# Edge loop of a graph-attention layer: one-hot turned and target scores fetched by bfloat16 matmuls

## The chip, the core and the metric

The kernel runs on one core of one Trainium2 chip. The metric is the device time of one execution in microseconds (us), the median of three runs. Engines are named as in the profile: PE is TensorE's matmuls and PEld its weight loads, DVE is VectorE, ACT is ScalarE, POOL is GpSimd, SP is SyncE; POOL and SP issue the transfers that matter here.

## The reference, cut to what matters

A graph-attention layer on 6250 nodes and 200000 edges (sorted by target), and after it a mixture of eight experts, which the change leaves alone. The part at hand:

```python
proj = (x @ Wp.T).reshape(-1, H, FO)              # H = 8 heads, FO = 32
scores_src = jnp.sum(proj * a_src, axis=-1)
scores_trg = jnp.sum(proj * a_trg, axis=-1)
s = scores_src[src] + scores_trg[trg]
s = jax.nn.leaky_relu(s, negative_slope=0.2)
s = s - jnp.max(s)
exp_s = jnp.exp(s)
denom = jax.ops.segment_sum(exp_s, trg, num_segments=N)
attn = exp_s / (denom[trg] + 1e-16)
weighted = proj[src] * attn[:, :, None]
out = jax.ops.segment_sum(weighted, trg, num_segments=N)
```

## The kernel before, in words

The phases follow each other: tables of the edges, a phase over the nodes that writes a row per node to memory (`table`: 256 projected values, 8 source scores, 8 target scores), the edge loop (`edge_phase`), routing, the experts, and a last sum. The change is in the edge loop.

The loop takes edges 128 at a time, four such groups to a set (`SET = 4`), two sets to a step, four sets (`K = 4`) to one turn of the loop; 98 turns make 392 sets. Sets have buffers of their own, numbered k = 0 to 3, and a step q has the sets 2q and 2q + 1. All targets of a step lie in one window of 128 nodes.

For a set each engine does this, in an order written out by hand:

- POOL gathers the rows of the source nodes by four indirect transfers (L555) into `rows[k]`, once the last use of that buffer has been weighed (`weigh_done`).
- DVE builds the one-hot matrix of edge against node in the window (`compare`, L625), 128 x 512 numbers, two sets ahead.
- PE turns that one-hot by four matmuls with an identity (`turn`, L574) into `turn_bank`, and ACT copies it to SBUF (`onehot_t`, L714).
- PE multiplies the turned one-hot with the window's target scores `st_w` (`target_scores`, L582): 9 columns, eight scores and a column of ones, which marks edges that have a node in this window. The result is `z`.
- DVE adds the gathered source scores and `z` (`add`, L634), applies the leaky slope (L637); ACT takes the exponential twice (L718 to PSUM as the factor, L720 as the row's last 8 columns); DVE multiplies the gathered rows with the factor (`weigh`, L643).
- PE sums over edges: one-hot times weighed rows, 264 columns, accumulated in PSUM over the two sets of a step (`sums`, L592). DVE adds the result to the window's rows from memory (`accumulate`, L659), and keeps a running maximum (`largest`, L650, L654).
- SP loads the scores of the window two steps on (`load_scores`, L746), stores the accumulated rows (L752) and loads the next ones (L749).

PE's order within a turn is, for u = 0 to 3: turn of set u + 2, sums of set u, target scores of set u + 2. DVE's is: add, weigh, compare for u + 2, and then accumulate (even u) or largest (odd u). ACT's is: exponentials of u, indices, copy of the turned one-hot of u + 2. The one-hot is declared as float32r for the turn and read as float32 by the sums; the turned one-hot and `st_w` are float32. An fp32 matmul stands as two matmul records and two weight loads in the profile.

## Time and profile before

| what | value |
|---|---|
| runs | 3959.17, 3959.6, 3974.4 us; median 3959.6 |
| profiled execution | 3966.53 us, its span 3964.9 us |
| granted TensorE clock, mean over the span | 0.735 |
| PE busy | 2781.6 us (70%) |
| DVE busy | 1817.0 us (46%) |
| POOL busy | 1748.2 us (44%) |
| ACT busy | 873.9 us (22%) |

The span is the time from the first to the last instruction. An engine's busy time leaves out register, branch, semaphore and transfer-issuing instructions. The ends of matmuls in the profile are modelled. The granted clock is a share of 2.4 GHz. "Releaser" is what ended an engine's idle time, inferred from the signals between engines; "issue" is time in which the engine waited for nothing that the profile shows, and "remote" is a signal without an instruction's end next to it.

### The profile page before, as it was taken

The numbers are of one execution on the slowest core, as the hardware profiler recorded it, in microseconds if no ns is written. First come the engines' busy times: TensorE is split into PE (matmuls) and PEld (weight loads), VectorE is DVE, ScalarE is ACT, GpSimd is POOL, SyncE is SP. The second block draws the span as 40 slices with busy tenths as digits, with TensorE's granted clock in tenths as the row PEclk, the third lists the DMA queues.
The fourth block names the chain that finished last, engine by engine and source line by source line (L and its number), as shares of the span: only waits on it lengthen the run. The fifth ranks groups of instructions, "written<-read, shape, count | busy, mean of one in ns | idle before, by whom it ended". The sixth has DMA issues, their size and how long they took to land. (4 is left out here: it accounts for less than half of the span.)

```text
span 3964.9 us, 52520 instructions
## 1 busy us (share of the span) xinstructions
PE 2781.6 (70%) x14065; PEld 2400.4 (61%) x14066; DVE 1817.0 (46%) x4809; ACT 873.9 (22%) x2715; POOL 1748.2 (44%) x1828
## 2 busy tenths in 40 slices
PE   5757777787777777777768777777303439999991
PEld 4446566665655656666656666656302339999991
DVE  5533333343333334444334434333576546665654
ACT  2211111111111111111111111111101124555540
POOL 0045555655555555556555555555103632221210
PEclk8976776767677776776676767677655559999995
DMA  4333333333333333334333333333332242221216
GB/s 148 114 101 105 108 106 102 108 106 101 107 102 107 105 106 107 108 105 109 105 102 108 103 106 106 106 102 108 95 114 66 67 123 65 68 84 49 65 44 200
DMA packets 256279, 400.63 MB, mean 101 GB/s; under 512 B 76674, under 2 KB 187739, under 8 KB 255625
## 3 DMA queue, kind: packets, MB, share of 16 engines
q0 software_dynamic: 98560, 262.95, 24.2%
q1 hardware_dynamic: 138165, 117.93, 9.7%
q10 hardware_dynamic: 19540, 19.60, 1.5%
q8 instruction: 4, 0.07, 0.0%
q14 instruction: 10, 0.08, 0.0%
HBM read 318.49 MB, written 81.71 MB: 101 GB/s over the span
## 5 line engine op out<-in xcount | busy, mean ns | idle before, releaser
L555 POOL DMA_INDIRECT rows<-proj_table,idx x1568 | 1483.1, 946 | 1320.7 <-DVE weighed L643 576.3
L592 PE MATMUL banks<-weighed,onehot 128*128 128x264 f32 x3136 | 1176.0, 540 | 0.0
L582 PEld LDWEIGHTS banks<-st_w,onehot_t 128*128 128x128 f32 x3152 | 555.6, 256 | 652.2 <-ACT onehot_t L714 489.8
L592 PEld LDWEIGHTS banks<-weighed,onehot 128*128 128x128 f32 x3136 | 820.1, 274 | 174.9
L582 PE MATMUL banks<-st_w,onehot_t 128*128 128x9 f32 x3152 | 539.4, 300 | 529.2 <-ACT onehot_t L714 433.3
L643 DVE TENSOR_TENSOR weighed<-rows,banks 128x1024 f32<-128x1024 f32 x392 | 478.6, 1221 | 543.2 <-ACT banks L718 348.3
L714 ACT COPY onehot_t<-banks 128x512 f32<-128x512 f32 x394 | 230.9, 586 | 2154.2 <-remote 1373.3
L574 PE MATMUL banks<-ident_r,onehot 128*128 128x128 f32 x1576 | 352.7, 362 | 132.4 <-DVE onehot L625 96.2
L634 DVE TENSOR_TENSOR raw_score<-rows,banks 128x32 f32<-128x32 f32 x392 | 72.7, 185 | 763.2 <-remote 550.2
L574 PEld LDWEIGHTS banks<-ident_r,onehot 128*128 128x128 f32 x1576 | 294.0, 262 | 153.2 <-DVE onehot L625 111.9
L1368 POOL DMA_INDIRECT results_by_token<-yrow,goes_to x104 | 108.9, 1047 | 477.8 <-DVE yrow L1316 350.6
L625 DVE SCALAR_TENSOR_TENSOR onehot<-banks,base_tab,dst_tab 128x512 fp32r<-128x512 f32 x394 | 293.5, 745 | 0.0
L1255 ACT ACTIVATE hid<-banks,params 128x256 f32<-128x256 f32 x416 | 197.9, 477 | 266.8 <-PE banks L1211 260.3
L1211 PE MATMUL banks<-f_xth,w1h 128*128 128x256 f32 x832 | 236.2, 284 | 27.4 <-ACT hid L1255 14.4
L1110 POOL DMA_INDIRECT tokens_by_expert<-r_xn,slot x100 | 118.1, 1181 | 278.7 <-issue 233.6
L1304 DVE TENSOR_TENSOR hidl<-hid,hidh 128x256 fp32r<-128x256 f32 x416 | 169.8, 424 | 148.9 <-ACT hidh L1249 134.4
L1211 PE MATMUL banks<-f_xth,w1l 128*128 128x256 f32 x832 | 234.4, 282 | 0.0
L1211 PE MATMUL banks<-f_xtl,w1h 128*128 128x256 f32 x832 | 234.3, 282 | 0.0
L659 DVE TENSOR_TENSOR accbuf<-accbuf,banks 128x264 f32<-128x264 f32 x197 | 83.6, 424 | 238.0 <-remote 193.0
L1211 PEld LDWEIGHTS banks<-f_xth,w1h 128*128 128x128 f32 x832 | 158.4, 190 | 30.9 <-ACT hid L1255 15.9
L1224 PE MATMUL banks<-w2h,hidh 128*128 128x256 f32 x832 | 170.4, 286 | 0.0
L1224 PE MATMUL banks<-w2l,hidh 128*128 128x256 f32 x832 | 166.2, 281 | 0.0
(214 smaller groups left out, 2855.4 us busy)
## 6 DMA issues: line engine op xcount, KB each, us to landing
accbuf<-acc_rows SPq DMA_DIRECT2D x197, 132.0 KB
acc_rows<-accbuf SPq DMA_DIRECT2D x197, 132.0 KB
rows<-proj_table,idx POOLq DMA_INDIRECT x1568
w_raw<-in_L_ffn_W_dram POOLq DMA_DIRECT2D x16, 1024.0 KB
xrow<-tokens_by_expert SPq DMA_DIRECT2D x106, 128.5 KB
c_y<-results_by_token SPq DMA_DIRECT2D x10, 1120.0 KB
proj_table<-trow ACTq DMA_DIRECT2D x50, 132.8 KB
acc_rows<-clear SPq DMA_DIRECT2D x5, 1320.0 KB, 12.9
```

Source lines behind the costliest of these rows:

```text
L555: nc.gpsimd.indirect_dma_start(rows[k][:, i, :], None, table, bass.IndirectOffsetOnAxis(ap=idx[k][:, i:i + 1], axis=0)).then_inc(gathered[ ...
L574: mm = nc.tensor.matmul(turn_bank[:, i * P:(i + 1) * P], onehot[k][:, i, :], m["ident_r"][:], start=True, stop=True)
L582: mm = nc.tensor.matmul(z[k][:, i, :], onehot_t[k % 2][:, i * P:(i + 1) * P], st_w[k // 2][:], start=True, stop=True)
L592: mm = nc.tensor.matmul(acc_bank[k // 2][:, 0:ROW], onehot[k][:, i, :].bitcast(F32), weighed[:, k * SET + i, :], start=(k % 2 == 0 and i = ...
L625: nc.vector.scalar_tensor_tensor(onehot[k][:], node_row.unsqueeze(1).to_broadcast(shape), m["base_tab"][:, bass.ds(2 * it + ahead // 2, 1) ...
L643: nc.vector.tensor_tensor(weighed[:, k * SET:(k + 1) * SET, 0:D].rearrange("p s (h f) -> p s h f", h=H), rows[k][:, :, 0:D].rearrange("p s ...
L714: nc.scalar.copy(onehot_t[k % 2][:], turn_bank[:]).then_inc(turn_copied[k], 1)
L1110: nc.gpsimd.indirect_dma_start(xg, bass.IndirectOffsetOnAxis(ap=slot[u][k][:], axis=0), xn[:, u, k, :], None).then_inc(sent[u], 16)
L1211: mm = nc.tensor.matmul(h_bank[j % HB][:, 0:TOK], w[:, s, k, at], v[:, k, :], start=(k == 0 and n == 0), stop=(k == KD - 1 and n == 2))
L1224: mm = nc.tensor.matmul(y_bank[h][:, 0:D], v[:, j, h * P:(h + 1) * P], w[:, s, j, :], start=(j == 0 and n == 0), stop=(j == JH - 1 and n = ...
L1255: nc.scalar.activation(hid[:, j, :], h_bank[j % HB][:, 0:TOK], ACT.Gelu, bias=params[:, s, B1 + j:B1 + j + 1]).then_inc(h_ready[j % HB], 1)
L1304: nc.vector.tensor_tensor(hidl[:, j, :], hid[:, j, :], hidh[:, j, :].bitcast(F32), ALU.subtract).then_inc(hid_low, 1)
```

## The change

The one-hot becomes a plain float32 tile. The turn reads it as bfloat16: of each float32 one or zero the upper half is the same number in bfloat16, so the view `onehot16` takes every second 16-bit element; the identity is a bfloat16 copy. The turned one-hot is stored in bfloat16. The target scores are split on DVE into three bfloat16 parts, whose sum is the float32 score: a rounded copy, the rounded rest, and the rest of that. `st_w` holds the three parts and the ones, 25 columns in place of 9, and `z` has 25 columns; DVE sums the three parts of `z` (`tensor_reduce`) before it adds the source scores. The sums stay in float32. SP now loads the raw scores into `st_raw` once the split before has read it. At the loop's start SP also clears ten semaphores of the node phase.

```diff
--- before.py
+++ after.py
@@ -48,7 +48,8 @@
 COLS = EC * P * Q
 NO_NODE = 16384
 TROW = ROW + H
-ZC = H + 1
+PARTS = 3
+ZC = PARTS * H + 1
 ACC_TILES = -(-(N + P) // P)
 PASSES = -(-N // P)
 CLEAR_ROWS = 10
@@ -302,6 +303,7 @@
         xt_psum, xt_ready, projected, trow_ready, srow_ready, dve_out = (sems(s) for s in (
             "xt_psum", "xt_ready", "projected", "trow_ready", "srow_ready", "dve_out"))
         trow_stored, srow_stored = sems("trow_stored"), sems("srow_stored")
+        m["spent_by_nodes"] = [*x_loaded, *norm_step, *std_done, *trow_stored, *srow_stored]
         block = ctx.enter_context(nc.Block())
         LOADS = 7
 
@@ -507,23 +509,30 @@
             return [sb(f"{name}{k}", shape, dt) for k in range(n)]
 
         idx, rows = tiles("idx", [P, SET], I32), tiles("rows", [P, SET, TROW])
-        onehot, onehot_t = tiles("onehot", [P, SET, P], F32R), tiles("onehot_t", [P, SET * P], n=2)
+        onehot, onehot_t = tiles("onehot", [P, SET, P]), tiles("onehot_t", [P, SET * P], BF16, n=2)
+        onehot16 = [o[:].bitcast(BF16).rearrange("p s (e half) -> p s e half", half=2)[:, :, :, 1] for o in onehot]
+        ident16 = sb("ident16", [P, P], BF16)
+        target = tiles("target", [P, SET, H])
         raw_score, score = tiles("raw_score", [P, SET, H]), tiles("score", [P, SET, H])
         weighed = sb("weighed", [P, K * SET, ROW])
         masked, runmax = (sb(name, [P, 2, SET, H]) for name in ("masked", "runmax"))
-        st_w, accbuf = tiles("st_w", [P, ZC], n=2), tiles("accbuf", [P, ROW], n=2)
+        st_raw, st_rest = tiles("st_raw", [P, H], n=2), tiles("st_rest", [P, H], n=2)
+        st_w, accbuf = tiles("st_w", [P, ZC], BF16, n=2), tiles("accbuf", [P, ROW], n=2)
         top, peak = sb("edge_top", [P, 1]), sb("peak", [1, 1])
 
         acc_bank, turn_bank = bank[0:2], bank[2]
         z = [b[:, 0:SET * ZC].rearrange("p (s h) -> p s h", s=SET) for b in bank[3:3 + K]]
         z_step = [banks[:, 3 + 2 * q:5 + 2 * q, 0:SET * ZC].rearrange("p k (s h) -> p k s h", s=SET) for q in range(2)]
+        z_parts = [zk[:, :, 0:PARTS * H].rearrange("p s (q h) -> p s h q", q=PARTS) for zk in z]
         factor = [b[:, 256:256 + SET * H].rearrange("p (s h) -> p s h", s=SET) for b in bank[3:3 + K]]
         node_row = bank[7][:, 0:P]
 
         idx_ready, gathered, onehot_ready, turned = (sems(s) for s in ("idx_ready", "gathered", "onehot_ready", "turned"))
         turn_copied, z_ready, scored, factor_ready = (sems(s) for s in ("turn_copied", "z_ready", "scored", "factor_ready"))
         exp_ready, weigh_done, sum_done = (sems(s) for s in ("exp_ready", "weigh_done", "sum_done"))
-        st_loaded, acc_loaded, acc_added = (sems(s, 2) for s in ("st_loaded", "acc_loaded", "acc_added"))
+        st_loaded, st_ready, acc_loaded, acc_added = (sems(s, 2) for s in (
+            "st_loaded", "st_ready", "acc_loaded", "acc_added"))
+        st_step = sem("st_step")
         acc_stored, added, maxed, peak_dve, peak_pe = (sem(s) for s in (
             "acc_stored", "added", "maxed", "peak_dve", "peak_pe"))
         windows_moved, windows_read, forgotten = (sem(s) for s in ("windows_moved", "windows_read", "forgotten"))
@@ -571,13 +580,13 @@
             def turn(k, count):
                 pe.wait_ge(onehot_ready[k], count)
                 for i in range(SET):
-                    mm = nc.tensor.matmul(turn_bank[:, i * P:(i + 1) * P], onehot[k][:, i, :],
-                                          m["ident_r"][:], start=True, stop=True)
+                    mm = nc.tensor.matmul(turn_bank[:, i * P:(i + 1) * P], onehot16[k][:, i, :],
+                                          ident16[:], start=True, stop=True)
                 mm.then_inc(turned[k], 1)
 
-            def target_scores(k, count, count16):
+            def target_scores(k, count):
                 pe.wait_ge(turn_copied[k], count)
-                pe.wait_ge(st_loaded[k // 2], count16)
+                pe.wait_ge(st_ready[k // 2], count)
                 for i in range(SET):
                     mm = nc.tensor.matmul(z[k][:, i, :], onehot_t[k % 2][:, i * P:(i + 1) * P], st_w[k // 2][:],
                                           start=True, stop=True)
@@ -589,32 +598,31 @@
                 pe.wait_ge(exp_ready[k], now)
                 pe.wait_ge(weigh_done[k], nxt)
                 for i in range(SET):
-                    mm = nc.tensor.matmul(acc_bank[k // 2][:, 0:ROW], onehot[k][:, i, :].bitcast(F32),
+                    mm = nc.tensor.matmul(acc_bank[k // 2][:, 0:ROW], onehot[k][:, i, :],
                                           weighed[:, k * SET + i, :], start=(k % 2 == 0 and i == 0),
                                           stop=(k % 2 == 1 and i == SET - 1), skip_group_check=True)
                 mm.then_inc(sum_done[k], 1)
 
             def body(c, it, w):
                 now, nxt = value_of(pe, c + 1), value_of(pe, c + 2)
-                now16, nxt16 = value_of(pe, 16 * c + 16), value_of(pe, 16 * c + 32)
                 for u in range(K):
                     ahead = (u + 2) % K
                     turn(ahead, now if u < 2 else nxt)
                     sums(u, now, nxt)
-                    target_scores(ahead, now if u < 2 else nxt, now16 if u < 2 else nxt16)
+                    target_scores(ahead, now if u < 2 else nxt)
 
             for k in range(K - 1):
                 pe.sem_inc(sum_done[k], 1)
             nc.tensor.matmul(acc_bank[1][:, 0:ROW], m["zero16"][:, 0:P], m["zero16"][:], start=True, stop=True
                              ).then_inc(sum_done[K - 1], 1)
-            pe.wait_ge(peak_dve, 3)
+            pe.wait_ge(peak_dve, 4)
             for k in range(2):
                 turn(k, 1)
-                target_scores(k, 1, 16)
+                target_scores(k, 1)
             over_passes(pe, body)
-            pe.wait_ge(peak_dve, 4)
+            pe.wait_ge(peak_dve, 5)
             nc.tensor.transpose(bank[7][0:1, 0:P], top[:], m["ident"][:]).then_inc(peak_pe, 1)
-            pe.wait_ge(peak_dve, 5)
+            pe.wait_ge(peak_dve, 6)
             nc.tensor.matmul(bank[7][:, P:P + 1], m["ones"][0:1, :], peak[:], start=True, stop=True).then_inc(peak_pe, 1)
 
         @block.vector
@@ -628,12 +636,27 @@
                     m["dst_tab"][:, bass.ds(2 * G * it + ahead * SET, SET)].unsqueeze(2).to_broadcast(shape),
                     ALU.add, ALU.is_equal).then_inc(onehot_ready[k], 1)
 
+            def split_scores(q, steps, loaded):
+
+                st, rest, parts = st_raw[q], st_rest[q], st_w[q]
+                dve.wait_ge(st_loaded[q], loaded)
+                nc.vector.tensor_copy(parts[:, 0:H], st[:]).then_inc(st_step, 1)
+                dve.wait_ge(st_step, steps[0])
+                nc.vector.tensor_tensor(rest[:], st[:], parts[:, 0:H], ALU.subtract).then_inc(st_step, 1)
+                dve.wait_ge(st_step, steps[1])
+                nc.vector.tensor_copy(parts[:, H:2 * H], rest[:]).then_inc(st_step, 1)
+                dve.wait_ge(st_step, steps[2])
+                nc.vector.tensor_tensor(parts[:, 2 * H:3 * H], rest[:], parts[:, H:2 * H], ALU.subtract
+                                        ).then_inc(st_ready[q], 1)
+
             def add(k, c, it, now):
                 dve.wait_ge(z_ready[k], now)
+                nc.vector.tensor_reduce(target[k][:], z_parts[k], X, ALU.add).then_inc(added, 1)
+                dve.wait_ge(added, 2 * K * c + 2 * k + 1)
                 dve.wait_ge(gathered[k], 16 * SET * (it + 1))
-                nc.vector.tensor_tensor(raw_score[k][:], rows[k][:, :, D:ROW], z[k][:, :, 0:H], ALU.add
+                nc.vector.tensor_tensor(raw_score[k][:], rows[k][:, :, D:ROW], target[k][:], ALU.add
                                         ).then_inc(added, 1)
-                dve.wait_ge(added, K * c + k + 1)
+                dve.wait_ge(added, 2 * K * c + 2 * k + 2)
                 nc.vector.scalar_tensor_tensor(score[k][:], raw_score[k][:], SLOPE, raw_score[k][:],
                                                ALU.mult, ALU.max).then_inc(scored[k], 1)
 
@@ -649,7 +672,7 @@
                 dve.wait_ge(exp_ready[2 * q + 1], now)
                 nc.vector.tensor_tensor(
                     masked[:], weighed[:, q * G:(q + 1) * G, D:ROW].rearrange("p (k s) h -> p k s h", k=2),
-                    z_step[q][:, :, :, H:ZC].to_broadcast([P, 2, SET, H]), ALU.mult).then_inc(maxed, 1)
+                    z_step[q][:, :, :, ZC - 1:ZC].to_broadcast([P, 2, SET, H]), ALU.mult).then_inc(maxed, 1)
                 dve.wait_ge(maxed, 4 * c + 2 * q + 2)
                 nc.vector.tensor_tensor(runmax[:], runmax[:], masked[:], ALU.max).then_inc(maxed, 1)
 
@@ -661,10 +684,15 @@
 
             def body(c, it, w):
                 now, nxt, now16 = value_of(dve, c + 1), value_of(dve, c + 2), value_of(dve, 16 * c + 16)
+                nxt16 = value_of(dve, 16 * c + 32)
                 for u in range(K):
                     add(u, c, it, now)
                     weigh(u, now)
                     compare((u + 2) % K, it, u + 2, now if u < 2 else nxt)
+                    if u % 2 == 0:
+                        q = u // 2
+                        dve.wait_ge(z_ready[2 * q + 1], now)
+                        split_scores(q, [value_of(dve, 6 * c + 6 + 3 * q + n) for n in (1, 2, 3)], nxt16)
                     if u % 2:
                         largest(u // 2, c, now)
                     elif u == 0:
@@ -690,10 +718,13 @@
                 dve.sem_inc(weigh_done[k], 1)
             dve.sem_inc(acc_added[0], 1)
             for q in range(2):
-                nc.vector.memset(st_w[q][:, H:ZC], 1.0).then_inc(peak_dve, 1)
+                nc.vector.memset(st_w[q][:, ZC - 1:ZC], 1.0).then_inc(peak_dve, 1)
+            nc.vector.tensor_copy(ident16[:], m["ident"][:]).then_inc(peak_dve, 1)
             nc.vector.memset(runmax[:], 0.0).then_inc(maxed, 1)
             nc.vector.tensor_copy(node_row, m["iota"][:]).then_inc(peak_dve, 1)
-            dve.wait_ge(peak_dve, 3)
+            dve.wait_ge(peak_dve, 4)
+            for q in range(2):
+                split_scores(q, [3 * q + n for n in (1, 2, 3)], 16)
             for k in range(2):
                 compare(k, 0, k, 1)
             _, count = over_passes(dve, body, next_windows)
@@ -743,7 +774,7 @@
                 return first
 
             def load_scores(q, first):
-                sp.dma_start(st_w[q][:, 0:H], table[bass.ds(first, P), ROW:TROW]).then_inc(st_loaded[q], 16)
+                sp.dma_start(st_raw[q][:], table[bass.ds(first, P), ROW:TROW]).then_inc(st_loaded[q], 16)
 
             def load(q, first):
                 sp.dma_start(accbuf[q][:], acc_rows[bass.ds(first, P), :]).then_inc(acc_loaded[q], 16)
@@ -755,13 +786,15 @@
                 now, nxt = value_of(sp, c + 1), value_of(sp, c + 2)
                 for j in range(2):
                     done, here, ahead = (base(2 * it + j + d) for d in (0, 1, 3))
-                    sp.wait_ge(z_ready[2 * j + 1], now)
+                    sp.wait_ge(st_ready[j], now)
                     load_scores(j, ahead)
                     sp.wait_ge(acc_added[1 - j], nxt if j else now)
                     store(1 - j, done)
                     sp.wait_ge(acc_stored, value_of(sp, 16 * (2 * c + j + 1)))
                     load(j, here)
 
+            for done in m["spent_by_nodes"]:
+                sp.sem_clear(done)
             for j in range(2):
                 load_scores(j, base(1 + j))
             load(1, base(0))
```

## Rows read from the trace of the kernel before

**Rows 1.** The page's first line.

```profile
span 3964.9 us, 52520 instructions
```

**Rows 2.** Busy time in one window, the edge loop; first numbers: window, us.

```profile
core 0: us, PE busy (x) PEld busy (x) DVE busy (x) ACT busy (x) POOL busy (x), PEclk, DMA share, GB/s
228.00:2818.00 2590.00, 1929.39 (x7850) 1611.14 (x7850) 1026.71 (x2159) 432.31 (x1570) 1483.12 (x1568) 0.70 0.39 105
```

**Rows 3.** The gather's line L555: durations (ns), and its engine's idle time before it.

```profile
L555 POOL DMA_INDIRECT rows<-proj_table,idx x1568: 940/946/1142, 228.0 to 2804.9; - x196
...
  DVE weighed L643: 576.3, 138
  issue: 518.4, 1429
```

**Rows 4.** Timeline of weight loads, edge loop at 1.2 GHz (start, length, instruction).

```profile
1010.29 0.97 PEld L574 LDWEIGHTS banks<-ident_r,onehot 128*128 128x128 f32 x4
1011.15 3.19 PEld L592 LDWEIGHTS banks<-weighed,onehot 128*128 128x128 f32 x8
1014.44 2.06 PEld L582 LDWEIGHTS banks<-st_w,onehot_t 128*128 128x128 f32 x8
1016.38 0.55 PEld L574 LDWEIGHTS banks<-ident_r,onehot 128*128 128x128 f32 x2
```

**Rows 5.** Timeline of weight loads at 2.4 GHz, the loop's end, gathers over.

```profile
2806.24 0.53 PEld L574 LDWEIGHTS banks<-ident_r,onehot 128*128 128x128 f32 x4
2806.69 1.64 PEld L592 LDWEIGHTS banks<-weighed,onehot 128*128 128x128 f32 x8
2808.36 1.08 PEld L582 LDWEIGHTS banks<-st_w,onehot_t 128*128 128x128 f32 x8
2809.70 0.52 PEld L574 LDWEIGHTS banks<-ident_r,onehot 128*128 128x128 f32 x4 [0.25 <-DVE onehot L625]
```

**Rows 6.** Timeline of a stall; in brackets the engine's idle time before, and releaser.

```profile
994.23 0.66 PE L574 MATMUL banks<-ident_r,onehot 128*128 128x128 f32 x4 [1.05 <-DVE onehot L625]
...
994.73 1.99 PE L592 MATMUL banks<-weighed,onehot 128*128 128x264 f32 x8
...
998.07 0.95 POOL L555 DMA_INDIRECT rows<-proj_table,idx  x1 [0.30 <-issue]
1001.45 0.19 DVE L634 TENSOR_TENSOR raw_score<-rows,banks 128x32 f32<-128x32 f32 x1 [6.88 <-remote]
1001.51 0.59 ACT L714 COPY onehot_t<-banks 128x512 f32<-128x512 f32 x1 [8.93 <-remote]
...
1004.35 0.95 POOL L555 DMA_INDIRECT rows<-proj_table,idx  x1 [5.33 <-DVE weighed L643]
```

**Rows 7.** Windows of 5 us in that stall; columns as in rows 2.

```profile
1000.00:1005.00 5.00, 2.62 (x12) 2.52 (x12) 2.88 (x7) 1.10 (x4) 0.66 (x1) 0.50 0.04 17
```

**Rows 8.** The page's costliest groups: busy, mean ns, then idle before and releaser.

```profile
L714 ACT COPY onehot_t<-banks 128x512 f32<-128x512 f32 x394 | 230.9, 586 | 2154.2 <-remote 1373.3
...
L634 DVE TENSOR_TENSOR raw_score<-rows,banks 128x32 f32<-128x32 f32 x392 | 72.7, 185 | 763.2 <-remote 550.2
```

**Rows 9.** Timeline of bfloat16 weight loads in the routing phase, at 1.2 GHz.

```profile
3077.09 0.23 PEld L1087 LDWEIGHTS banks<-mask,lower 125*125 125x125 bf16 x1
...
3077.41 0.23 PEld L1087 LDWEIGHTS banks<-mask,lower 125*125 125x125 bf16 x1
```

**Rows 10.** Small DVE instructions by line and shape: busy us, mean ns, idle before.

```profile
L1309 DVE CAST goes_to<-goes_next 128x1 int32<-128x1 f32 x104 | 11.2, 145 | 5.5 <-DMA results_by_token<-yrow,goes_to 5.5
...
L984 DVE TENSOR_TENSOR before<-before,mask 125x8 bf16<-125x8 bf16 x25 | 4.7, 187 | 0.9
L987 DVE TENSOR_REDUCE place<-junk 125x4 f32<-125x32 f32 x25 | 4.6, 185 | 0.9
...
L223 DVE TENSOR_REDUCE base_tab<-banks 128x196 f32<-128x392 f32 x1 | 0.6, 567 | 3.2 <-PE banks L260 3.2
```

**Rows 11.** Timeline of dependent small DVE instructions before the node phase.

```profile
29.48 0.15 DVE L234 TENSOR_SCALAR span<-span 128x1 f32<-128x1 f32 x1
29.67 0.15 DVE L236 CAST span_int<-span 128x1 int32<-128x1 f32 x1
```

## The prediction, made before the change was run

> **What bounds the kernel now.** I read the page's first part, then the loop as one window, then the gather's own line with what it waited for, then three short timelines.
>
> The edge loop is 2590 of the 3964.9 us of the span [rows 1, 2]. In it TensorE is busy 1929 us, VectorE 1027, GpSimd 1483: nobody is full. The gather's line L555 closes the account. It runs from 228.0 to 2804.9 us plus its last 0.95, that is 2577.9 us, and this is exactly 1483.1 us busy, 518.4 us idle on "issue" (1429 times, 0.36 each) and 576.3 us waiting for VectorE's weighing, 138 times, 4.18 us each [rows 3]. So GpSimd has a pace of its own, (1483.1 + 518.4) / 392 = 5.11 us per set of four gathers, and a set costs 6.6 us on average because of those 138 waits. A wait means that all four buffers of gathered rows are full and the next set has not been weighed.
>
> Why is it not weighed? There are two answers in the trace.
>
> First, TensorE's pace at its lower clock. Over the loop the granted clock is 0.70 [rows 2]; with two levels, 1.0 (2.4 GHz) and 0.5 (1.2 GHz), it stands at 1.2 GHz for x of the time where 0.5x + (1 - x) = 0.70, x = 0.60. In a stretch at 1.2 GHz the weight loads follow each other without a gap: turn at 1010.29, sums at 1011.15, scores at 1014.44, next turn at 1016.38 [rows 4]. That is 0.86 + 3.29 + 1.94 = 6.09 us per set, 0.98 more than GpSimd's pace. At 2.4 GHz the same three take 0.45 + 1.67 + 1.08 = 3.2 us [rows 5].
>
> Second, late results. In the stall of [rows 6] TensorE's last sums begin at 994.73 and are shown ended by 996.72, the turn before them by 994.89; yet the copy L714 that waits for that turn starts at 1001.51 and the add L634 at 1001.45, both released by "remote", a signal with no instruction's end beside it. GpSimd's last gather of the batch starts at 998.07, and the memory traffic falls to 17 GB/s from 1000 to 1005 [rows 7]: the results are seen about when the gathers have drained. Then add, exponential and weighing follow, and the next gather starts at 1004.35, after 5.33 us idle. Over the loop "remote" is 1373 of 2154 us of L714's idle time and 550 of 763 of L634's [rows 8]. Where no gather is left, after 2805.9, there is no such delay and a set takes 3.45 us (2806.24 to 2809.70), the turn waiting a little for VectorE's one-hot [rows 5]. So late results go with running gathers; why, no row says.
>
> **The change part by part.** *Turn, to bfloat16.* Four matmuls of 128 columns in place of four in fp32r. The nearest bfloat16 rows are route's counts: 125x125 loads 0.107 us apart at 1.2 GHz (3077.09 to 3077.41 is three steps) [rows 9], with 8 columns behind each. If 128 columns hide behind the next load, four cost 0.43 us; if they don't, the price stays that of now, 0.86. I take 0.65.
>
> *Target scores, to bfloat16.* Eight loads and matmuls (each fp32 one stands as two) become four with 25 columns: 4 x 0.107 = 0.43 us by [rows 9], against 1.94. Even at the double it would be 0.86. I take 0.43. The sums stay in fp32: 3.29.
>
> TensorE at 1.2 GHz thus goes from 6.09 to 3.29 + 0.65 + 0.43 = 4.37 us per set (4.15 to 5.01 by the bounds), under GpSimd's 5.11 in any case. At 2.4 GHz it had been under it already.
>
> *Parts summed.* One reduction per set, 96 elements from PSUM to 32, ahead of the add. Between the 32-element reduction (0.185) and the one of 392 (0.567) [rows 10] that is 0.185 + 64 x 0.382 / 360 = 0.25 us. It lies between z and the add, which the weighing and so the gather wait for.
>
> *Split.* Four small VectorE instructions per step of two sets, each waiting for the one before. Single small casts and bfloat16 differences take 0.14 to 0.19 [rows 10], and of a chain of dependent ones the next starts 0.19 us later (29.48, 29.67) [rows 11]: 4 x 0.2 = 0.8 us a step, 0.4 a set. Behind the split on VectorE stand the accumulation L659 and the next set's add; for them wait the next step's sums, SP's store, and the gather. The wait for z in front of it costs nothing by itself, since the add behind it needs the same z.
>
> VectorE's chain goes from 3.45 to 3.45 + 0.25 + 0.4 = 4.1 us per set, under 5.11, so GpSimd's pace covers it in steady flow. Without that cover, with VectorE last everywhere, it would be 392 x 0.65 = 255 us. In a stall it is not covered: there the release is serial, and each remaining wait grows by 0.25, and by 0.8 more where the set is the second of its step, 0.65 on average.
>
> *At no cost:* the score load by SP now waits for the split instead of z and comes no later than it is used, a loop turn ahead; it has the store and load of the accumulator behind it on SP as before. Ten semaphore clears on SP and the cast of the identity come before the loop; no row prices a clear, but ten at the 0.19 of [rows 11] are 2 us, and the first four sets are being gathered meanwhile. The copy L714 writes half the bytes from as many elements; I leave it at its price. One-hot as plain fp32 is as many elements as before.
>
> *Sum.* At 1.2 GHz there are 0.60 x 392 = 235 sets, and 235 x 0.98 = 230 us of the 576 come from TensorE's pace; this goes. The other 346 us are late results and stay: 138 x 346 / 576 = 83 waits, which grow by 0.65, +54. Net -176. The profiled execution was 3966.5 us, 6.9 above the median of the runs, 3959.6. So 3959.6 - 176 = 3784, rounded to 3785.
>
> A page's rule speaks against the split. Rows first: the gather instruction takes 940, 946 and 1142 ns (least, median, greatest) beside all that VectorE does now [rows 3]; no single-source copy from SBUF is among that. A cast that held GpSimd for its 0.15 us twice a step would be 196 x 2 x 0.15 = 59 us, and the time 3785 + 59 = 3844. The Trainium skill, SBUF — State Buffer, section "Who interferes with whom", has such a lock: VectorE's copies and casts in two-port modes and GpSimd shut each other out, so that descriptors are not written. No run here shows it for eight columns.
>
> **The rivals.** *A, the forecast* (0.44): 3785, own range 3690 to 3880.
>
> *B, the late results go too* (0.17). If they come of TensorE being crowded (20 matmul records a set now, 16 after, and far fewer columns), its relief lets GpSimd run at its pace: 3959.6 - 576 = 3384 at best, some waits left, 3420; 3384 to 3640. For it: the delays come mostly where TensorE has been driven hard. Against: they end with the gathers, not with TensorE's work.
>
> *C, slower* (0.20). All 138 waits are late results, TensorE's saving falls into time in which it waits anyway, and the release is longer by reduction and split: 138 x 0.65 = 90, that is 4050; 3990 to 4105 (138 x 1.05 = 145 if the split is always in it). It decides as soon as the batch between waits stays at its present 392 / 138 = 2.8 sets. For it: the remote share in [rows 8] is the larger part of both idle times. Against: [rows 4], where TensorE is without a gap while GpSimd should be a set ahead.
>
> *D, nothing* (0.13). As C, but the additions hide in the same delay: 3935 to 3985.
>
> *E, the casts hold GpSimd* (0.06): 3844, as above.
>
> **How the numbers follow.** About 0.5%, 20 us, is what a measurement of this kernel can tell from no change. Faster by more: A, B, E and a quarter of D, 0.44 + 0.17 + 0.06 + 0.03 = 0.70. Slower: C, 0.20, and 0.01 of D. Same: the rest of D, 0.09. The time is A's, 3785. For eight in ten, 3460 leaves out about half of B (0.09) and 4020 about half of C (0.10).
>
> **What would show it.** L582 should have four matmuls of about 0.1 us each a set, L574 0.43 to 0.86 at 1.2 GHz; the reduction 0.25; the split's four 0.8 a step. GpSimd's waits for the weighing should fall from 576 to about 400 us and from 138 to about 80, each longer. If they stay near 138 and reach 660, C is right; if they fall under 100 us, B. If gathers take much over 946 ns, E. The granted clock may sink, since TensorE works less; this costs nothing while 4.37 is under 5.11. The forecast goes wrong if the split between pace and late results (230 to 346) is wrong, since one clock average carries it.

## The result, and the profile after

The changed kernel is slower: 4100.0 us (median of 10 runs) against 3959.3 us (10 runs), a ratio of 1.036 (95% interval 1.034 to 1.038). The forecast was 3785 us, 3460 to 4020; the time lies in rival C's range, 3990 to 4105. The profiled execution of the changed kernel took 4096.2 us with a span of 4094.5, 129.6 more than [rows 1].

First the gather's own line, as in [rows 3]: durations in ns, first and last start, idle time before it by releaser (us, times).

```profile
L564 POOL DMA_INDIRECT rows<-proj_table,idx x1568: 940/947/1145, 230.0 to 2926.8; - x196
...
  DVE weighed L666: 768.1, 154
  issue: 446.0, 1413
```

The loop is 120 us longer from first to last gather (2696.8 against 2576.9 us), and the line accounts for all of it: waits for the weighing +191.8, "issue" -72.4. The gathers themselves are as long as before, so the casts don't hold GpSimd: rival E is out. C's own sign, waits that stay near 138 and reach 660 us, is overshot: they are 154 and 768 us. Now the edge loop as one window, with the columns of [rows 2].

```profile
228.00:2960.00 2732.00, 1235.87 (x6292) 936.71 (x6291) 1245.75 (x3363) 463.41 (x1576) 1483.72 (x1568) 0.73 0.37 100
```

TensorE has 694 us less to do, VectorE 219 more, and the loop is longer. From the page's costliest groups, to be read beside [rows 8]:

```profile
L745 ACT CAST onehot_t<-banks 128x512 bf16<-128x512 f32 x394 | 231.0, 586 | 2085.3 <-remote 1416.2
...
L654 DVE TENSOR_REDUCE target<-banks 128x32 f32<-128x96 f32 x392 | 99.0, 252 | 572.5 <-remote 530.1
```

Idle time that ends by "remote" is no smaller than before for the copy (1416 against 1373). A stall of the changed kernel, a timeline with the columns of [rows 6]:

```profile
1005.63 0.40 PE L583 MATMUL banks<-ident,onehot 128*128 128x128 bf16 x4 [0.82 <-DVE onehot L633]
...
1011.93 0.95 POOL L564 DMA_INDIRECT rows<-proj_table,idx  x1 [0.30 <-issue]
1014.76 0.17 DVE L643 CAST st_w<-st_raw 128x8 bf16<-128x8 f32 x1 [9.19 <-remote]
...
1015.27 0.59 ACT L745 CAST onehot_t<-banks 128x512 bf16<-128x512 f32 x1 [11.29 <-remote]
...
1015.45 0.42 DVE L682 TENSOR_TENSOR accbuf<-accbuf,banks 128x264 f32<-128x264 f32 x1
1015.80 0.25 DVE L654 TENSOR_REDUCE target<-banks 128x32 f32<-128x96 f32 x1
...
1016.86 1.22 DVE L666 TENSOR_TENSOR weighed<-rows,banks 128x1024 f32<-128x1024 f32 x1 [0.36 <-ACT banks L749]
...
1018.88 0.94 POOL L564 DMA_INDIRECT rows<-proj_table,idx  x1 [6.00 <-DVE weighed L666]
```

The turn was done by 1006.03, as the profile models its end, and is seen at 1015.27, 2.4 us after the last gather's end. Only then come split, accumulation, reduction, add, exponential and weighing, one after the other, and GpSimd has stood for 6.00 us.

GpSimd's idle stretches of over 0.6 us between two gathers, grouped by length, show what changed. They are counted from the starts and ends of the 1568 gathers in each trace, with the kernels of the experiments below; the last columns say how often a batch between two stalls was of one, two, three or four sets.

```
               number (sum, us) of stalls        batches of
kernel         0.6-4 us      over 4 us      sum   1    2    3    4
before         93 (192)      93 (482)       674   39   53   66    -
after          13 (25)       125 (753)      778   3    3    116   -
e1 PE alone    9 (16)        126 (690)      707   1    2    118   -
e4 DVE alone   145 (284)     77 (399)       683   64   108  22    -
e5             114 (308)     86 (412)       720   11   149  12    -
e6             10 (17)       96 (679)       696   3    -    5     86
e7             8 (9)         127 (729)      738   1    -    118   -
e8             24 (35)       185 (858)      893   8    173  -     -
```

The few batches that are no whole number of sets are left out of the last columns. Before, half of the stalls were short and the batches mixed. After, nearly every batch is three sets and nearly every stall a long one: 6.02 us on average against 5.18.

### The profile page after: what moved, and what is told of

Same layout as the page of the kernel before. It is cut to its first block and busy times, and to the rows that moved or that the text cites. A ratio compares the mean times of both kernels' runs of the same rounds, so it can differ in the third digit from the quotient of the medians.

```text
span 4094.5 us, 51249 instructions
## 1 busy us (share of the span) xinstructions
PE 2090.5 (51%) x12489; PEld 1729.7 (42%) x12490; DVE 2031.5 (50%) x5994; ACT 904.0 (22%) x2715; POOL 1749.1 (43%) x1828
## 5 line engine op out<-in xcount | busy, mean ns | idle before, releaser
L601 PE MATMUL banks<-weighed,onehot 128*128 128x264 f32 x3136 | 1057.6, 495 | 0.0
L601 PEld LDWEIGHTS banks<-weighed,onehot 128*128 128x128 f32 x3136 | 748.9, 251 | 142.8
L745 ACT CAST onehot_t<-banks 128x512 bf16<-128x512 f32 x394 | 231.0, 586 | 2085.3 <-remote 1416.2
L591 PE MATMUL banks<-st_w,onehot_t 128*128 128x25 bf16 x1576 | 108.4, 183 | 949.1 <-ACT onehot_t L745 898.5
L591 PEld LDWEIGHTS banks<-st_w,onehot_t 128*128 128x128 bf16 x1576 | 96.7, 107 | 1077.3 <-ACT onehot_t L745 954.7
L583 PE MATMUL banks<-ident,onehot 128*128 128x128 bf16 x1576 | 201.2, 269 | 534.6 <-DVE onehot L633 411.8
L654 DVE TENSOR_REDUCE target<-banks 128x32 f32<-128x96 f32 x392 | 99.0, 252 | 572.5 <-remote 530.1
L583 PEld LDWEIGHTS banks<-ident,onehot 128*128 128x128 bf16 x1576 | 115.8, 116 | 562.6 <-DVE onehot L633 430.6
L643 DVE CAST st_w<-st_raw 128x8 bf16<-128x8 f32 x198 | 35.3, 178 | 623.2 <-remote 533.5
L633 DVE SCALAR_TENSOR_TENSOR onehot<-banks,base_tab,dst_tab 128x512 f32<-128x512 f32 x394 | 293.7, 746 | 0.0
```

What stands on the lines that cost most here:

```text
L583: mm = nc.tensor.matmul(turn_bank[:, i * P:(i + 1) * P], onehot16[k][:, i, :], ident16[:], start=True, stop=True)
L591: mm = nc.tensor.matmul(z[k][:, i, :], onehot_t[k % 2][:, i * P:(i + 1) * P], st_w[k // 2][:], start=True, stop=True)
L601: mm = nc.tensor.matmul(acc_bank[k // 2][:, 0:ROW], onehot[k][:, i, :], weighed[:, k * SET + i, :], start=(k % 2 == 0 and i == 0), stop=(k ...
L633: nc.vector.scalar_tensor_tensor(onehot[k][:], node_row.unsqueeze(1).to_broadcast(shape), m["base_tab"][:, bass.ds(2 * it + ahead // 2, 1) ...
L745: nc.scalar.copy(onehot_t[k % 2][:], turn_bank[:]).then_inc(turn_copied[k], 1)
```

## Experiments

Each ratio is to the kernel before in the same job (3917 to 3967 us, by chip), with its 95% interval.

**The two parts, alone (e1 to e4).** e1 keeps the TensorE part and takes out the reduction and the split's last three instructions:

```diff
-nc.vector.tensor_copy(parts[:, 0:H], st[:]).then_inc(st_step, 1)
...
-nc.vector.tensor_tensor(parts[:, 2 * H:3 * H], rest[:], ...).then_inc(st_ready[q], 1)
+nc.vector.tensor_copy(parts[:, 0:H], st[:]).then_inc(st_ready[q], 1)
...
-nc.vector.tensor_reduce(target[k][:], z_parts[k], X, ALU.add).then_inc(added, 1)
-nc.vector.tensor_tensor(raw_score[k][:], rows[k][:, :, D:ROW], target[k][:], ALU.add
+nc.vector.tensor_tensor(raw_score[k][:], rows[k][:, :, D:ROW], z[k][:, :, 0:H], ALU.add
```

> The TensorE part alone: turn and scores in bfloat16 as in the changed kernel, 25 columns, but no reduction and of the split only its first cast; the scores' second and third parts are left out (zero). If the 576 us of waits before had been part pace (230) and part late results (346), as forecast, the pace part goes and nothing grows: 3785 - 54 = 3730 us. If all waits are late results (rival C), TensorE's saving falls into waiting time: the time is that of before plus one cast per step at most, 3960 to 3990 us.

Measured: 4015.5 us, 1.011 (1.007 to 1.015). The forecast's 3730 is out by 285 us, and C's "nothing" is too low as well: the lighter TensorE by itself costs 51 us by the medians (43 by the ratio, between 26 and 60 by its interval).

e2 takes out only the reduction, e3 only three of the split's four (the respective lines of e1).

> The changed kernel without the reduction; the add takes the first part alone, so the low parts of the scores are left out. Split in full. Rival C: each of the about 150 waits is shorter by the reduction's 0.25 us: 4100 - 38 = 4062 us. If only the number of sets in flight matters and not the serial release: 4100 us.

> The changed kernel with the reduction, but of the split only its first cast (the second and third part zero, so left out). Rival C: the waits lose three of four split instructions, 0.6 us, in half of them to all: 4100 - 46 to 4100 - 92, 4008 to 4054 us. If the split is hidden behind late results: 4100 us.

Measured: e2 4055.5 us, 1.021 (1.017 to 1.025); e3 4052.3 us, 1.020 (1.016 to 1.024). So on the light TensorE the reduction costs 44 us and the three split instructions 48 by the medians (60 and 65 by the ratios, whose intervals are 17 us to either side); together 92, and e1, without both, lies 85 under the changed kernel. Of the changed kernel's long stalls 65 are of 5 to 6 us and 57 longer; in e1 it is 123 and 1. In 59 of the 125 the split starts ahead of the weighing that ends the stall, and these last 6.5 us on average, the other 66 5.6 (counted from the trace).

e4 keeps the additions and puts TensorE's types back (the scores keep 25 columns):

```diff
-onehot, onehot_t = tiles("onehot", [P, SET, P]), tiles("onehot_t", [P, SET * P], BF16, n=2)
+onehot, onehot_t = tiles("onehot", [P, SET, P], F32R), tiles("onehot_t", [P, SET * P], n=2)
...
-st_w, accbuf = tiles("st_w", [P, ZC], BF16, n=2), ...
+st_w, accbuf = tiles("st_w", [P, ZC], n=2), ...
```

> VectorE's additions alone: split (four instructions) and reduction of 96 elements as in the changed kernel, but one-hot, turn and scores in the old types (fp32r and fp32, scores with 25 columns). Rival C: TensorE's types don't matter, 4100 us or a little over. The forecast's account: old pace part (230) stays, waits grow by 0.65 each: 3960 + 90 = 4050 us; then the TensorE part would have to have cost 50 us by itself, which nothing in the forecast allows.

Measured: 3976.0 us, 1.003 (1.0005 to 1.005). Both expectations missed: the same additions that cost 85 us on the light TensorE cost 11 on the old one. The gather's rows of e1 and of e4, from the view by line (count | busy, mean | idle and releasers):

```profile
L564 POOL DMA_INDIRECT rows<-proj_table,idx x1568 | 1482.3, 945 | 1372.1 <-DVE weighed L657 693.8 <-issue 450.4 <-ACT idx L734 227.9
```

```profile
L563 POOL DMA_INDIRECT rows<-proj_table,idx x1568 | 1486.6, 948 | 1325.6 <-issue 547.2 <-DVE weighed L665 546.7 <-ACT idx L740 231.8
```

With the old TensorE the waits for the weighing stay at 547 us and batches are of one and two sets; with the light one they are 694 and three.

**Giving TensorE its time back (e5, e8).** e5 puts four small fp32 matmuls ahead of each set's scores; e8 issues each bfloat16 matmul twice (turn) and four times (scores).

```diff
+    nc.tensor.matmul(z[k][:, i, 0:9], onehot[k][:, i, :], m["ident"][:, 0:9], start=True, stop=True)
...
-    mm = nc.tensor.matmul(z[k][:, i, :], onehot_t[k % 2][:, i * P:(i + 1) * P], st_w[k // 2][:],
+    for _ in range(4):
+        mm = nc.tensor.matmul(z[k][:, i, :], onehot_t[k % 2][:, i * P:(i + 1) * P], st_w[k // 2][:],
```

> The changed kernel plus four fp32 matmuls of 9 columns per set ahead of the scores, about the load that the old scores were (1.94 us a set at 1.2 GHz); their results are overwritten. The runs so far: the TensorE part alone is slower than before (4015), VectorE's additions alone with the old TensorE types cost 11 us (3976), both together 135 (4100). Theory L (the lighter TensorE is what costs: at the old load GpSimd's gathers come in flows of one to three sets, at the light load always in flows of three, each followed by a full wait): the time falls back towards 3976, 3970 to 4010 us, and the waits for the weighing fall from 154 and 768 us to about 550 us. Rival (the types or the order of the bfloat16 work cost, not its shortness, or the serial release decides): 4100 us or more.

> The changed kernel with each bfloat16 turn matmul issued twice and each scores matmul four times (same results), so that TensorE has roughly its old time per set with bfloat16 instructions alone. Theory L, if TensorE's time decides: 3970 to 4020 us. If the granted clock decides (bfloat16 work may hold it at 1.0 where fp32 work did not): late results all the time, 4100 us or more.

Measured: e5 1.026 (1.024 to 1.027), between its two expectations; e8 1.070 (1.068 to 1.072). e5 gives back three tenths of the loss, and e8 nearly doubles it: batches of two sets, 173 of them, nearly all with a stall of 4 to 5 us. In the loop TensorE is busy 1236 us in the changed kernel, 1538 in e8, 1844 in e5 and 1929 before; the times do not follow that order. So it is not TensorE's busy time that decides; theory L falls in that form. Nor is it the clock that e8's second theory named: the granted clock is 0.73 in e8's loop, as in the changed kernel's.

**What holds the results (e6, e7, e9).** e6 lets the sums read high halves, `onehot16` and a bfloat16 view of `weighed`; e7 gathers from a narrow view of the table (and clears the row buffers once, ahead of the loop).

```diff
-acc_bank[k // 2][:, 0:ROW], onehot[k][:, i, :], weighed[:, k * SET + i, :], ...
+acc_bank[k // 2][:, 0:ROW], onehot16[k][:, i, :], weighed16[:, k * SET + i, :], ...
```

> The changed kernel with the sums in bfloat16 as well (the high halves of the one-hot and of the weighed rows; the low halves of the weighed rows are left out). TensorE then needs about 1.7 us a set at 1.2 GHz. If late results need TensorE at 2.4 GHz, and such light work leaves the granted clock at 0.5, results are on time and GpSimd runs at its own pace of 5.11 us a set: 4100 - 768 + some waits, 3350 to 3500 us. If any lighter TensorE only lets GpSimd run further ahead (theory L without the clock): 4100 us or more, waits of 750 us or more.

```diff
+narrow = table.rearrange("n r -> (n r)")[0:6250 * 16].rearrange("(n c) -> n c", c=16)
-    rows[k][:, i, :], None, table,
+    rows[k][:, i, 0:16], None, narrow,
```

> The changed kernel with the same gather instructions, but each row 16 numbers from a narrow view of the table in place of 264 and 8 (the rest of each row stays zero, so the gathered values are left out). If the gathers' memory traffic holds TensorE's results back, they come on time: waits for the weighing under 150 us, 3400 to 3500 us. If GpSimd's descriptor work holds them back, whatever is moved: 4050 to 4100 us.

Measured: e6 1.027 (1.025 to 1.029), e7 1.035 (1.033 to 1.038). The loop's window in e6, then in e7 (columns of [rows 2]):

```profile
228.00:2855.00 2627.00, 655.36 (x4680) 407.52 (x4680) 1227.33 (x3313) 447.81 (x1562) 1483.45 (x1568) 0.50 0.38 103
```

```profile
228.00:2883.00 2655.00, 1208.96 (x6230) 916.86 (x6231) 1237.08 (x3321) 455.59 (x1558) 1480.26 (x1568) 0.74 0.12 25
```

In e6 the clock is at 0.50 all through, TensorE is busy a quarter of the time, and GpSimd's batches are nearly all of four sets, with a long stall behind each; the time is between its two ranges. In e7 a quarter of the bytes move, and nothing gets better. Neither the clock nor the traffic's bytes hold the results. In e7's stalls the gathers' last packet ends 1.0 us after the last gather instruction, in the changed kernel's 1.5; the copy of the turned one-hot still starts 2.4 us after that instruction, there 2.5 (medians over the long stalls, counted from the traces; 3.0 in e6). So the results follow the end of GpSimd's instructions more closely than that of the packets. The number of rows per gather was not changed in any run.

e9 lets every matmul raise a semaphore, twelve signals a set in place of three (`mm.then_inc(tick, 1)` behind all but the last of each group).

> The changed kernel in which every matmul of the loop, not only the last of its group, raises a semaphore when it is done, so that the trace shows when each one ended. Theory S (TensorE is slowed, not stopped, while GpSimd issues gathers): in a stall the four turn matmuls and the fp32 sums are done one by one, spread over the 5 to 10 us, about one per gather (1.25 us). Theory W (done on time, the news of it is held): the semaphores of a whole group rise together, within 0.1 us, when the gathers stop. Time as the changed kernel, 4080 to 4120 us.

Measured: 4107.8 us (one run). A stall there, as a timeline:

```profile
1018.93 0.40 PE L584 MATMUL banks<-ident,onehot 128*128 128x128 bf16 x4 [1.36 <-DVE onehot L640]
1019.17 2.00 PE L606 MATMUL banks<-weighed,onehot 128*128 128x264 f32 x8
...
1024.24 0.95 POOL L565 DMA_INDIRECT rows<-proj_table,idx  x1 [0.30 <-issue]
1027.96 0.59 ACT L752 CAST onehot_t<-banks 128x512 bf16<-128x512 f32 x1 [10.68 <-remote]
...
1032.20 0.95 POOL L565 DMA_INDIRECT rows<-proj_table,idx  x1 [7.02 <-DVE weighed L673]
```

And TensorE's semaphores in that stretch, in order, as the trace records them:

```
1016.16                turn (its matmuls began at 1014.55)
1019.75                one matmul of the sums behind it
1023.40                one
1026.93                one
1027.66 to 1028.10     thirteen: end of those sums, 3 of the scores, their end, 3 of the
                       turn of 1018.93, its end, 3 of the sums of 1019.17, their end
```

While gathers run, one signal comes every 3.6 us; 2.5 us after the last gather instruction ended (1025.19) thirteen come 0.037 us apart. The last sums alone take 2.00 us by their row, and their four signals come within 0.15 us, so the work had been done and the news was held: theory W. That signals pass singly before, W did not say. It is not this stall alone: in 108 of e9's 119 long stalls nine signals or more come within 0.5 us, a median 2.4 us after the last gather instruction. The single signals before are less regular elsewhere, mostly 0.7 to 5 us apart, and the trace lacks some of the signals. VectorE's are not late in this stretch: its one-hot (1018.13, 0.74 us) releases the turn at 1018.93 while gathers run.

**Making GpSimd pause (e10, e11, e12, e13, e16).** A small instruction of GpSimd that nobody needs, and a wait for it: after each gather (e10, 128 columns), after each set (e11, 1024; e13, 16), after every second set (e16, 16). e12 has no pause; GpSimd waits for the set's scores (`pool.wait_ge(z_ready[k], now)`).

```diff
+    nc.gpsimd.iota(pause[:, 0:16], [[1, 16]], base=0, channel_multiplier=0, ...).then_inc(paused, 1)
+    tired = value_of(pool, K * c + k + 1)
+    pool.wait_ge(begun, 1)
+    pool.wait_ge(paused, tired)
```

> The changed kernel, with a small instruction of GpSimd (128 columns of a counter, about 0.25 us, and a wait for it) after every gather, so that its own pace falls from 5.1 to about 6.5 us per set. If TensorE's lateness comes of GpSimd's gathers following each other too closely, results come on time, and the pace alone sets the loop: 392 x 6.5 = 2548 us, a total of about 3950 us with few waits. If the lateness stays per gather whatever the gap, the pause adds to the present loop: 4100 + 392 x about 0.7 (what isn't hidden in the waits) = 4350 us.

> As the run before, but one longer instruction (1024 columns, about 1 us) after each set's four gathers: pace about 6.3 us per set. If a pause between sets lets TensorE's results through (they came within about 1 us after the gathers stopped), the loop follows that pace: 392 x 6.3 = 2470 us, a total of 3880 us. If not, as the run before: 4350 us.

> The changed kernel, with GpSimd waiting for the target scores of a set before it gathers that set, so that it can't run further ahead than TensorE's results. If the long waits come only of GpSimd running ahead to full buffers, it stops earlier and for shorter, only as long as the results take to come through (about 1 us and 1 us of copy and scores): flows of one or two sets, (9.5 + 2.5) / 2 = 6.0 us per set, a total of about 3800 us. If what comes late must be caught up anyway, the gaps only come more often: 4100 us or more.

> The changed kernel with a pause of GpSimd after each set as in the run with 1024 columns, but 16 columns. There a set took (1492 + 393 + 731) / 392 = 6.67 us, no wait for the weighing was left and every result of TensorE was on time; the counter's 1.00 us falls to about 0.12. If results stay on time: 392 x 0.88 = 345 us less than 4003, 3660 us. If the shorter pause no longer lets them through: the waits for the weighing come back, 4000 to 4100 us.

> The changed kernel with the 16-column pause after every second set only. If results are held from about 4 us after gathers begin, until they pause, the second set of each pair finds them held and the pause of about 1 us is too short to catch up: waits come back, 3850 to 4050 us. If any regular pause does: GpSimd's pace (5.1 + 5.8) / 2 = 5.45 us, 3530 us.

Measured (e10 and e11 lie outside both of their expectations, e13 between its two): e10 4622.2 us, 1.165 (1.161 to 1.168): no wait for the weighing is left, but four pauses a set, each with its wait, make a pace of 8.2 us, (3461.9 - 231.1) / 392. e11 4002.6 us, 1.009 (1.005 to 1.012); e13 3745.8 us, 0.955 (0.953 to 0.956); e16 3872.4 us, 0.988 (0.986 to 0.991); e12 4207.3 us, 1.060 (1.056 to 1.063). The gather's row in e11 and in e13:

```profile
L566 POOL DMA_INDIRECT rows<-proj_table,idx x1568 | 1492.4, 952 | 957.1 <-issue 731.0 <-ACT idx L748 226.1
```

```profile
L566 POOL DMA_INDIRECT rows<-proj_table,idx x1568 | 1488.2, 949 | 1030.0 <-issue 663.3 <-ACT idx L748 238.8 <-DVE weighed L673 124.4
```

Whether TensorE's signals are on time, the copy of the turned one-hot tells, in e11 and in e13:

```profile
L752 ACT CAST onehot_t<-banks 128x512 bf16<-128x512 f32 x394 | 230.9, 586 | 876.5 <-PE banks L590 501.0 <-issue 375.5
```

```profile
L752 ACT CAST onehot_t<-banks 128x512 bf16<-128x512 f32 x394 | 230.9, 586 | 1790.6 <-remote 1355.5 <-PE banks L590 340.2 <-issue 94.9
```

With the long pause no copy waits for "remote", every wait for the weighing is gone, and the pause itself is the price. With the short one the signals are still late: 1355.5 us of "remote" against 1416.2 in the changed kernel, but in 233 idle times of 5.8 us in place of 140 of 10.1 (counted from the traces). That is enough for GpSimd: 124 of 768 us of waits for the weighing are left, and the price is small. With one pause for two sets 340 us are left. In e10 and e12, as in e11, no copy waits for "remote". In e12 this is so although 182 of GpSimd's batches are eight gathers without a pause; it is slow because GpSimd waits 1129 us for the scores. So signals on time are not by themselves a gain.

**What the change is worth then (e14, e15, e17, e18).** e14 is the kernel before with e13's pause; e15 drops the sums' semaphore and lets VectorE take the scores' signal, raised behind the sums, for it; e17 is e15 with the pause; e18 is e1 with the pause.

```diff
-                mm.then_inc(sum_done[k], 1)
-                dve.wait_ge(sum_done[k], count)
-                dve.wait_ge(sum_done[2 * q + 1], summed)
+                dve.wait_ge(z_ready[3 - 2 * q], summed)
```

> The kernel before with the same 16-column pause. If results are on time there as well, its limit is GpSimd's paced 5.8 us or TensorE at 1.2 GHz, 6.09 us a set, whichever ends later: between the run above and 392 x 0.3 = 120 us more, 3660 to 3780 us; what it lies above the run above is what the change is worth when results come on time. If the old TensorE work leaves results late: waits of 500 us or more, about 3950 us.

> The changed kernel without the semaphore that the sums raise: VectorE takes the scores' semaphore, raised behind the sums in TensorE's order, as sign that the sums are done. Two of TensorE's signals per set in place of three. If what delays is that the signals pass singly and slowly while gathers run (in the run with a signal per matmul they came about 3.6 us apart in a stall), a third fewer lets GpSimd run longer: 3900 to 4050 us. If a held signal waits for the gathers' end however many there are: 4080 to 4110 us.

> The changed kernel with the 16-column pause after each set and without the sums' semaphore. The pause took the changed kernel to 0.9545 of before (3746 us), the missing semaphore to 1.0304 from 1.0362. If both help separately: 0.9545 - 0.006 = 0.949, about 3720 us. If the pause already does what fewer signals do: 0.954 to 0.956.

> The TensorE part alone (no reduction, of the split only its first cast; the second and third part of the scores are left out) with the 16-column pause. The forecast's claim that VectorE's additions hide under GpSimd's pace wherever no result is late: 0.950 to 0.955 of before, at most 15 us under the changed kernel with the pause. If they stay on the path even so: 85 us less, as without the pause (4016 against 4100), 0.933 of before.

Measured: e14 3765.3 us, 0.961 (0.959 to 0.962); e15 4039.7 us, 1.030 (1.029 to 1.032), inside the range of its first theory, but only 0.6% better than with three signals, and 119 of its batches are still three sets, so GpSimd does not run longer; e17 3747.3 us, 0.956 (0.953 to 0.959), no better than e13; e18 3703.4 us, 0.945 (0.942 to 0.947), between its two expectations. The gather's row in e14 and in e18:

```profile
L557 POOL DMA_INDIRECT rows<-proj_table,idx x1568 | 1488.3, 949 | 1043.6 <-issue 661.1 <-ACT idx L717 237.8 <-DVE weighed L650 141.7
```

```profile
L566 POOL DMA_INDIRECT rows<-proj_table,idx x1568 | 1487.9, 949 | 981.8 <-issue 709.2 <-ACT idx L741 228.5 <-DVE weighed L664 39.1
```

Of the waits for the weighing 142 us are left in the kernel before, 124 in e13, 39 in e18, where VectorE has least to do between TensorE's signal and the weighing. So with the short pause the whole change is worth 0.6%, 20 to 25 us (e13 against e14). Its TensorE part gains 1.6%, 62 us (e18 against e14), and VectorE's additions take 1.0%, about 40 us of it (e13 against e18). The expectations of e14 and e18 speak of results on time; they are not ("remote" before the copy: 1232.1 us in e14, 1448.5 in e18), so what the change is worth without late signals stays open. e13 leaves nothing out and beats both kernels: 0.955 of before, and 0.9545 / 1.0362 = 0.921 of the changed one.

## Why the prediction was wrong, point by point

*The failing step* is the division of the 576 us: "230 us of the 576 come from TensorE's pace; this goes". In the trace before, 482 of the 576 us are 93 long waits and only 92 are 35 short ones; 100 us more of short stalls, 58 of them, stand under "issue", which the prediction took for GpSimd's own pace (its 5.11 us a set; back to back a gather starts every 1.25 us, 5.0 a set). That all short stalls together, 192 us, come near 230 is luck, and that TensorE's pace ended them is not shown.

The short stalls did go (25 us left; 16 in e1). But the time did not go with them. With the lighter TensorE GpSimd ran on to three sets in nearly every batch, results stayed late, and the long stalls rose from 93 to 126 and from 482 to 690 us in e1. The step took pace and late results for two sums of which one can be taken away; they were two regimes of one loop. With the stall behind them, batches of one and two sets cost 6.4 us a set before (7.6 and 6.0), those of three 6.7, and e1, nearly all threes, 6.7 (counted from the traces). Why this TensorE brings batches of three is open: e8 shows that its busy time is not the reason.

*The late results* were to stay as 83 waits that grow by 0.65, +54. They didn't stay: 125 long stalls, 0.54 us longer each than in e1 by the reduction and, in about half, the split. That is 85 us by the medians (e1 against the changed kernel; 100 by the ratios). Rival C's 138 x 0.65 = 90 was this term nearly to the point. What C missed is e1's 51 us; the two make up 136 of the 141 between the medians.

*TensorE's terms* were about right in size. At 1.2 GHz, in e11 (the four turn matmuls take 0.61 us there, 0.40 where the granted clock is 1.00), a turn starts at 1006.28 and the sums behind it at 1006.68: 0.40, just under the forecast's bounds (0.65, 0.43 to 0.86). The scores' loads take 0.37 (forecast 0.43).

*VectorE's terms* were right in size: reduction 0.252 (0.25), split 1014.76 to 1015.54, 0.78 (0.8). That GpSimd's pace "covers it in steady flow" holds in e11, where signals are on time and no gather waits for the weighing, at 6.7 us a set. At 5.11 no run shows it; in e13 and e18, where signals are late, the additions cost some 40 us. The clock, which "may sink", rose from 0.70 to 0.73.

*At no cost*, SP's score load and the clears: no wait for the load shows in the stalls of the trace after, and the loop's first gather is 2.0 us later than before (230.0 against 228.0). That this equals the estimate for the clears is chance: with the same clears the first gather starts at 227.5 in e9, 228.0 in e13, 230.6 in e3 and 232.4 in e8.

*E*, the lock of VectorE's casts and GpSimd: the gathers take 940, 947 and 1145 ns against 940, 946 and 1142, and the 187 that overlap one of the split's casts take 946.7 on average, the others 946.2. The Trainium skill's rule (SBUF — State Buffer, "Who interferes with whom") does not show for these eight-column casts; whether they run in the two-port modes that it is about, no run shows. Of the same section's sentence that TensorE waits on no one at SBUF, e9 shows nothing to the contrary: TensorE's work was done and only its signals were late.

## What to carry to other kernels

When the trace shows waits of two kinds, ask what the engine that is set free will do next before you subtract one kind: here GpSimd only ran further ahead, into the longer wait. Here an average (clock, idle time) over a loop that alternates between two regimes could not be divided into parts that go and parts that stay; counting the batches and stalls one by one showed more. And look at "remote" releases first: a GpSimd instruction of 0.16 us in the right place and the wait for it brought the kernel before 3.9%, the whole change beside it 0.6%. It did so without bringing the signals on time: the row of the engine that waits for them, not the gain, says whether a remedy did what it was meant to do.

## What the runs showed of the hardware that was not expected

TensorE's signals can be held while GpSimd issues gathers: in e9's stall one every 3.6 us, then thirteen within 0.44 us, 2.5 us after the last gather instruction. It happens at either clock (0.50 throughout in e6) and with a quarter of the bytes (e7). It does not happen in e10, e11 and e12 (no idle time of the copy put down to "remote", in the changed kernel 1416 us), where GpSimd pauses after every gather, for longer after each set, or waits for the scores. With the short pause after each set it still does (1355.5 us in e13). The Trainium skill (Perfetto Trace Analysis, "Summary: the profiler window per engine type") says that a matmul's end in a profile is an estimate and that the travel of its semaphore is not in it; the trace agrees: in e9 the turn ends at 1019.33 by its row, and the copy that waits for it starts 8.6 us later.

What in the chip holds the signals is open. The usual batch does not go with the number of signals: it is three sets with 12 of them a set (e9), with 3 and with 2 (e15). One regularity is only counted, not tested: in the table of stalls the matmul records of a set times the sets of its usual batch are 12 x 4 (e6), 16 x 3 (after, e1, e7), 24 x 2 (e5), always 48, and 32 x 2 in e8, which does not fit; the 20 of the kernel before would give 2.4, and its batches are mixed. As if, e8 apart, the hold set in after a number of matmuls; a run that changed that number alone, with nothing else, was not made.
